# Sixteen sequences through two layers: maxima spread over other stages, half of the output projection moved, normalisation finished on ScalarE

**Profile.** How to read it: one execution, slowest core, us unless ns; L and a number is a source line. 1 busy time by engine, 2 the same in 40 slices (tenths; PEclk the granted TensorE clock), 3 DMA queues, 4 the chain that set the end, 5 groups by cost and what they waited for, 6 DMA issues and landing times.

```text
span 7706.2 us, 118054 instructions
## 1 busy us (share of the span) xinstructions
PE 6764.0 (88%) x33024; PEld 3444.7 (45%) x33024; DVE 5199.9 (67%) x11161; ACT 3680.9 (48%) x4999; POOL 1174.4 (15%) x1680
## 2 busy tenths in 40 slices
PE   7699898988989889898898988989889898898988
PEld 5245263452634536354363543535335363452633
DVE  5656667666675766856668566685766767666674
ACT  3353634536345363543645446354454544536345
POOL 1012021120211202012020120201202021120211
PEclk9799998998989999999999989999899999999989
DMA  1302102020120201102011030110301103011030
GB/s 41 52 7 38 21 24 41 7 48 11 26 38 7 49 16 31 28 7 49 16 35 24 7 53 12 35 24 7 57 8 35 24 7 57 7 38 21 14 50 7
DMA packets 141832, 207.99 MB, mean 27 GB/s; under 512 B 30192, under 2 KB 74224, under 8 KB 141168
## 3 DMA queue, kind: packets, MB, share of 16 engines
q1 hardware_dynamic: 141168, 199.78, 14.4%
HBM read 136.76 MB, written 58.72 MB: 25 GB/s over the span
## 4 chain that ended last, share of the span: by engine, by line
PE 49%; issue 24%; DVE 13%; POOL 7%; ACT 5%; DMA 1%; DVEq 1%; SPq 0%; POOLq 0%; ACTq 0%
PE banks L1100 13%; PE bank L1286 11%; PE bank L1257 10%; DVE neg L1019 8%; PE bank L1100 6%; PE banks L1318 4%; PE banks L1274 3%; POOL r L674 3%; ACT r L793 3%; PE banks L1107 2%; POOL ln_s L658 1%; POOL xs L663 1%; POOL xf L668 1%; PE bank L1107 1%; POOL ln_s L656 1%
## 5 line engine op out<-in xcount | busy, mean ns | idle before, releaser
L1019 DVE TENSOR_REDUCE neg<-bank 128x1 f32<-128x512 f32 x4096 | 2632.2, 685 | 560.3 <-PE bank L1257 516.5
L793 ACT ACTIVATE r<-banks 128x1024 f32<-128x1024 f32 x2048 | 2008.6, 1022 | 1368.2 <-PE banks L1274 1363.0
L1257 PE MATMUL bank<-k_stack,q_own 48*128 48x512 f32 x3072 | 848.0, 548 | 466.3 <-DVE neg L1019 313.9
L1286 PE MATMUL bank<-r,v_aug 128*32 128x512 f32 x8192 | 1202.7, 663 | 12.0 <-ACT r L793 10.0
L1257 PEld LDWEIGHTS bank<-k_stack,q_own 48*128 48x128 f32 x3072 | 317.4, 202 | 1406.8 <-DVE neg L1019 1146.0
L656 POOL TENSOR_TENSOR ln_s<-ln_s,cols 128x1 f32<-128x1 f32 x512 | 129.4, 253 | 4394.7 <-DVE ln_s L891 4394.7
L1274 PE MATMUL banks<-q_own,k_stack 50*128 50x512 f32 x3072 | 679.4, 470 | 46.1 <-ACT r L793 33.2
L1305 PE MATMUL banks<-r_a,w_f 128*128 128x512 f32 x1024 | 538.4, 646 | 73.3 <-DVE r L1063 72.9
L1100 PE MATMUL bank<-r 128*128 128x130 f32 (+1 forms) x3072 | 570.1, 312 | 13.0 <-DVE r L940 12.2
L1318 PE MATMUL banks<-w_f,r 128*128 128x256 f32 x2048 | 531.2, 396 | 29.7 <-DVE r L1063 19.7
L1100 PE MATMUL banks<-r_b,w_in 128*128 128x512 f32 x1024 | 497.5, 631 | 16.5 <-ACT r_b L720 10.1
(11 more groups left out here) (145 smaller groups left out, 8572.9 us busy)
## 6 DMA issues: line engine op xcount, KB each, us to landing
q_own<-q_scratch SPq DMA_DIRECT2D x576, 128.0 KB, 9.0
q_scratch<-q_parts SPq DMA_DIRECT2D x16, 2048.0 KB, 10.4
q_late<-q_scratch SPq DMA_DIRECT2D x192, 128.0 KB, 6.4
xs<-x SPq DMA_DIRECT2D x64, 256.0 KB, 3.5
out<-xf SPq DMA_DIRECT2D x32, 512.0 KB, 3.0
k_stack<-k_scratch SPq DMA_DIRECT2D x96, 128.0 KB, 7.0
k_scratch<-k_parts SPq DMA_DIRECT2D x16, 512.0 KB, 4.9
q_own<-m_parts SPq DMA_DIRECT2D x384, 8.0 KB, 1.9
```

The source lines that it names most:

```text
L793: a(probs[:, 4 * (c % 2) + h, :], ps03[:, lo:lo + 2, :].rearrange("p a n -> p (a n)"), ACT.Exp, scale=1.0 / HD ** 0.5).then_inc(S["p"], 1)
L1019: v.tensor_reduce(neg2[:, n, r:r + 1], src, AX.X, ALU.max, negate=True).then_inc(S["mx"], 1)
L1257: mm(bank[plan[key + (r,)][0][0]], q_buf[slot][rows, h, t * P:(t + 1) * P], k_stack[rows, u // 2, :], start=True, stop=True).then_inc(fill ...
L1286: last = mm(bank[7][32 * h:32 * h + 32, :], v_aug[:, TT * r + c, u // 2, :], probs[:, 4 * (c % 2) + h, r * HALF:(r + 1) * HALF], start=(c ...
```

**Timings so far.**

| | before |
|---|---|
| median of 3 runs | 7705.88 us (7702.33 to 7710.66) |
| the profiled execution, its own time | 7707.89 us |
| its span in the profile | 7706.2 us |
| TensorE busy | 6764.0 us (88%) |
| VectorE busy | 5199.9 us (67%) |
| ScalarE busy | 3680.9 us (48%) |
| GpSimd busy | 1174.4 us (15%) |
| mean granted clock of TensorE | 0.94 |

**Task.**

```python
def _L0_attn_ref(x, ...):                   # H, DK = 8, 64; elu(u) + 1 is phi
    S = g4 * S + jnp.einsum('bhi,bhj->bhij', kt, vt)
    z = g3 * z + kt
    num = jnp.einsum('bhij,bhi->bhj', S, qt)
    den = jnp.sum(z * qt, axis=-1, keepdims=True) + EPS
    ...
def _reference_tuple_inner(x, ...):         # L0 feed forward
    r = jax.nn.sigmoid(xr @ W_r.T); out = r * (jnp.square(jax.nn.relu(xk @ W_k.T)) @ W_v.T)
    ...
def _L1_attn_ref(x, ...):                   # 16 heads of 16, 4 key/value heads
    scores = jnp.einsum('bghnd,bhsd->bghns', q, k)
    attn = jax.nn.softmax(scores / SCALE, axis=-1)
    out = jnp.einsum('bghns,bhsd->bghnd', attn, v)
    return out @ Wo + bo
def _L1_ffn_ref(x, ...):                    # 1024 hidden
    q = hidden + quantum_phase * (w_imag * jnp.sin(theta + hidden * 0.1)) * 0.1
    return relu(q) @ W2 + b2
x = _layernorm(x + ...)                     # after each of the four
```

**Modification.** It makes these edits, each of them in one diff:

- units are numbered so that unit `u` has key/value head `u % 4` and half `u // 4` of the queries (before: `u // 2` and `u % 2`);
- the maxima of units 0, 1 and 2 (`WIDE = 3`) are spread over the feed forward and reduced in one VectorE operation over two banks; those of units 3 to 7 are spread over the attention up to shortly before unit 7. Second parts of `mt` and `tr` on VectorE get keys of their own, `ml` and `dv`, up to four keys later;
- `at` and `wo` of tokens 0 to 511 stand between the score groups of units 4 to 7;
- queries and keys go to DRAM and back in two halves, one after each half of the projections;
- the last operation of each normalisation is an activation on ScalarE; GpSimd makes its bias and scale columns;
- in the first attention the queries are no longer kept with zeros beside them: the scores use 64 rows of the array per head, values lose their zero window, and the decay of the state is multiplied on GpSimd.

```diff
-    o.append(("stack",))
+        o.extend([("pv", h), ("bo", h), ("stack", h)])
...
-    merge(ff[start:middle], maxima(0))
-    o.extend(ff[middle:middle + 2] + [("mt", 0)])
-    merge(ff[middle + 2:], maxima(1))
+    merge(ff[start:], spread(range(WIDE)))
+
+    first_half = {(KV, 3): [("at", 0, 0)], (KV + 1, 0): [("at", 0, 1)], (KV + 1, 2): [("wo", 0)]}
+    first_half.update({(KV + 2 + n // 3, 0 if n == 3 else 2 * n - 2): [("wo", n), ("nb", 3, n - 1)] for n in range(1, TT)})
...
-        merge(main[at + 3:end], maxima(u + 2) if u + 2 < NU else [])
+    end = main.index(("s", NU - 1, 0, 0)) - 8
+    merge(main[:end], spread(range(WIDE, NU)))
...
-    o.extend(("at", h, k) for h in range(2) for k in range(KD))
-    for t in range(NT):
+    o.extend(("at", 1, k) for k in range(KD))
+    for t in range(TT, NT):
...
-                g, j = u // 2, u % 2
+                g, j = u % KV, u // KV
...
+                        if u < WIDE:
+                            lo = plan[key][0][0] - 4
+                            full(dve, b, key)
+                            last = v.tensor_reduce(neg[:, u % 2, n:n + 1], ps47[:, lo:lo + 2, :].rearrange("p a n -> p (a n)"),
+                                                   AX.X, ALU.max, negate=True).then_inc(S["mx"], 1)
...
-                        g.tensor_tensor(ln_s[:, n % 2, 8:9], v, minus_half, ALU.pow).then_inc(S["ln_rstd"], 1)
+                        g.tensor_tensor(ln_s[:, n % 2, 8:9], v, minus_half, ALU.pow).then_inc(S["ln_pow"], 1)
+                        g.tensor_tensor(ln_s[:, n % 2, 11:12], ln_s[:, n % 2, 10:11], ln_s[:, n % 2, 6:7], ALU.subtract).then_inc(S["ln_pow"], 1)
+                        pool.wait_ge(S["ln_pow"], at(b, "ln_pow", 2 * n + 2))
+                        g.tensor_tensor(ln_s[:, n % 2, 12:13], ln_s[:, n % 2, 11:12], ln_s[:, n % 2, 8:9], ALU.mult).then_inc(S["ln_rstd"], 1)
...
+                        a((xs if key[1] < 2 else xf)[:, n % 8, :], ln_x[:, n % 2, :], ACT.Identity, bias=ln_s[:, n % 2, 12:13],
+                          scale=ln_s[:, n % 2, 8:9]).then_inc(S["ln_done"], 1)
...
-                        v.tensor_scalar((xs if key[1] < 2 else xf)[:, n % 8, :], ln_x[:, n % 2, :], ln_s[:, n % 2, 6:7], ln_s[:, n % 2, 8:9],
-                                        ALU.subtract, ALU.mult).then_inc(S["ln_done"], 1)
...
-                            product(bank[plan[sub][0][0]][:, 0:2 * P].rearrange("p (e n) -> p e n", e=2),
-                                    [(KT[:, p, c * P:(c + 1) * P], Qbd[:, p, :, c * P:(c + 1) * P])]).then_inc(fills(sub), 1)
+                                rows, p = slice(64 * e, 64 * e + 64), 2 * pp + j
+                                last = product(bank[4 + e][:, j * P:(j + 1) * P], [(KT[rows, p, cs], Qf[rows, p, cs])])
...
-                            terms = [(Am[:, p, e * P:(e + 1) * P], Vz[:, c, p, e * WIN:(e + 2) * WIN]) for e in range(2)]
+                                last = mm(o[:, (2 * j + e) * WIN:(2 * j + e + 1) * WIN], Am[:, p, e * P:(e + 1) * P], Vz[:, c, p, e * WIN:(e + 1) * WIN],
+                                          start=(e == 0 and not carried), stop=True, skip_group_check=True)
...
+                            pool.wait_ge(S["state"], at(b, "state", n - 1))
+                            g.tensor_tensor(faded[:, pp, :, :], state[:, c % 2, 2 * pp:2 * pp + 2, :],
+                                            c_pow[:, 2 * pp:2 * pp + 2].unsqueeze(2).to_broadcast([P, 2, 2 * WIN]),
+                                            ALU.mult).then_inc(S["faded"], 1)
```

More of the change, by code:

```diff
@@ L28 @@
 SLOTS = 6
+WIDE = 3
 MX_START = 10
@@ L128, in maxima, with spread @@
         return [("mx", u, n) for n in range(GR * TT)]
+    def spread(units):
+        keys = []
+        for u in units:
+            keys.extend(maxima(u))
+            if u - 1 in units:
+                keys.insert(len(keys) - GR * TT + 2, ("mt", u - 1))
+        return keys + [("mt", units[-1])]
     ff = feed_forward_order()
-    pieces = [i for i, key in enumerate(ff) if key[0] in ("h0", "h", "w20", "w2p", "w2")]
-    start, middle = pieces[MX_START], pieces[len(pieces) // 2 + MX_START // 2]
+    start = [i for i, key in enumerate(ff) if key[0] in ("h0", "h", "w20", "w2p", "w2")][MX_START]
     o.extend(ff[:start])
-    merge(ff[start:middle], maxima(0))
-    o.extend(ff[middle:middle + 2] + [("mt", 0)])
-    merge(ff[middle + 2:], maxima(1))
+    merge(ff[start:], spread(range(WIDE)))
+    first_half = {(KV, 3): [("at", 0, 0)], (KV + 1, 0): [("at", 0, 1)], (KV + 1, 2): [("wo", 0)]}
+    first_half.update({(KV + 2 + n // 3, 0 if n == 3 else 2 * n - 2): [("wo", n), ("nb", 3, n - 1)] for n in range(1, TT)})
     main = []
@@ L145, in sequence_order @@
                     main.append(("av", *last, h // 2))
[L146 to L154, removed]
-        merge(main[at + 3:end], maxima(u + 2) if u + 2 < NU else [])
-        at = end
-    o.extend(main[at:] + [("av", NU - 1, TT - 1, 0), ("av", NU - 1, TT - 1, 1), ("ot", NU - 1), ("tr", NU - 1)])
-    o.extend(("at", h, k) for h in range(2) for k in range(KD))
-    for t in range(NT):
+                if u:
+                    main.extend({(0, 3): [("ot", u - 1)], (1, 1): [("tr", u - 1)]}.get((c, h), []))
+                if h == 0:
+                    main.extend(first_half.get((u, c), []))
+    end = main.index(("s", NU - 1, 0, 0)) - 8
+    merge(main[:end], spread(range(WIDE, NU)))
+    o.extend(main[end:] + [("av", NU - 1, TT - 1, 0), ("av", NU - 1, TT - 1, 1), ("ot", NU - 1), ("tr", NU - 1)])
+    o.extend(("at", 1, k) for k in range(KD))
+    for t in range(TT, NT):
         o.append(("wo", t))
-        if 0 < t < NT - 1:
+        if t < NT - 1:
             o.append(("nb", 3, t - 1))
+    for first, second in (("mt", "ml"), ("tr", "dv")):
+        for u in range(NU):
+            i = at = o.index((first, u)) + 1
+            taken = 0
+            while i < len(o) and i < at + 4:
+                taken += {"mx": 2, "mt": 1, "tr": 1, "at": 1, "wo": 1}.get(o[i][0], 0)
+                if taken > 2 or o[i] == ("at", 1, 0):
+                    break
+                i += 1
+            o.insert(i, (second, u))
     return o
@@ L226, in plan_banks @@
         n = n_late if part == "last" else 0
-        m = 0
+        m = w = 0
         plan = {}
@@ L234, in plan_banks @@
             if k == "a":
-                subs = [(key[:3] + (2 * key[3] + j,), [4 + j]) for j in range(2)]
+                subs = [(key + (e,), [4 + e]) for e in range(2)]
             elif k == "u":
-                subs = [(key[:3] + (2 * key[3] + j,), [(n + j) % 4]) for j in range(2)]
-                n += 2
+                subs = [(key, [n % 4])]
+                n += 1
             elif k == "o":
                 subs = [(key, [6 + key[3]])]
+            elif k == "mx" and key[1] < WIDE:
+                subs = [(key, [4 + w % 4, 5 + w % 4])]
+                w += 2
+            elif k == "mt" and key[1] < WIDE:
+                subs = [(key, [4 + w % 4])]
+                w += 2
             elif k == "mx":
@@ L407, in program @@
         state = sb("state", [P, 2, NP0, 2 * WIN])
-        q_own = sb("q_own", [P, 4, GR, HALF], F32R)
-        q_buf = [q_own[:, i] for i in range(4)] + [r4_view(f"q_late{i}", [P, GR, HALF], 2048 * i)[:] for i in range(2)]
+        faded = sb("faded", [P, 2, 2, 2 * WIN])
+        q_own = sb("q_own", [P, 2, GR, HALF], F32R)
+        q_buf = [r2_view("q_first", [P, GR, HALF])[:], r3_view("q_second", [P, GR, HALF])[:], q_own[:, 0], q_own[:, 1]]
+        q_buf += [r4_view(f"q_late{i}", [P, GR, HALF], 2048 * i)[:] for i in range(2)]
         k_stack = sb("k_stack", [P, KV, HALF], F32R)
@@ L419, in program @@
         ln_s = sb("ln_s", [P, 2, 16])
-        ps = [ctx.enter_context(nc.psum_tensor(f"bank{b}", [P, HALF], F32)) for b in range(4, 8)]
+        ps47 = ctx.enter_context(nc.psum_tensor("bank", [P, 4, HALF], F32))
         ps03 = ctx.enter_context(nc.psum_tensor("banks", [P, 4, HALF], F32))
         plan = plans["loop"]
-        bank = [ps03[:, i, :] for i in range(4)] + [t[:, :] for t in ps]
+        bank = [t[:, i, :] for t in (ps03, ps47) for i in range(4)]
         order_of = {}
@@ L444, in given_back @@
                 return "phi", 2 * (key[1] * NP0 + key[2]) + (k == "k") + 1
-            if k in ("a", "u"):
-                return {"a": "am", "u": "state"}[k], (key[1] * TT + key[2]) * NP0 + key[3] + 1
+            if k == "a":
+                return "am", (key[1] * TT + key[2]) * NP0 + 2 * key[3] + key[4] + 1
+            if k == "u":
+                return "state", 2 * (key[1] * TT + key[2]) + key[3] + 1
             if k == "o":
@@ L559, in turn @@
                     if key[0] == "stack":
[L561 to L572, removed]
+                        h = key[1]
+                        cut = slice(h * HALF, (h + 1) * HALF)
+                        sp.wait_ge(S["parts"], at(b, "parts", 3 * (h + 1)))
```

(84 more changed lines are left out.)

146 lines of the change are left out of this document (63 added, 83 removed).

**Estimate beforehand.** In the second attention VectorE was taken to set the pace during maxima, ScalarE near the end. 15 + 8 + 7 + 5 - 7 = 28 us a turn, 448 over 16 turns, gave 7258, rounded up to 7275 us (7120 to 7430).

**After the run.** Slower: a run takes 0.76% more time than it did.

The kernel after the change took 7759.64 us (median of 4 runs, 7756.23 to 7770.39) beside 7704.10 us for the kernel before: a ratio of 1.0076, 95% interval 1.0058 to 1.0093. It became slower by 0.8%, where 5.6% faster was forecast.

A forecast was written before the change was run, and what follows sets the result against it.

The forecast's parts named there:

- Splitting the trip through DRAM should take most of the 8.6 us: Second attention's queries: moving them through DRAM in halves removes most of TensorE's 8.6 us wait, counted as 7 us a turn.
- The attention gets about 15 us shorter: Second attention: moving a third unit's maxima out takes 20.6 us off VectorE; ScalarE then sets the pace, about 15 us less a turn.
- The feed forward grows by about 7 us: Feed forward: 20 us more VectorE work, less what wide reductions and moved normalisations spare, so about 7 us longer a turn.
- The tail gives about 8 us: Last exponential to next sequence's first transposes, 15.3 us: half the tiles and an early half-input load take about 8 us off.
- The first attention saves 5 us: First attention, TensorE nearly full: scores in half the rows and narrower values save some 5 us of 17.8 us and neighbours.
- The strongest way to the other side: Normalisations and state updates wait for GpSimd, stalling ScalarE and TensorE 30 us a turn or more, near 7740 us; slower: 0.03.

**Why the prediction was wrong.**

The kernel after the change took 7759.6 us, slower by 0.8%, and I had forecast 7275 us, between 7120 and 7430 us, with a chance of only 0.03 that it would become slower. The main cause is the order of the transfers after the projections. The change splits the trip of queries and keys through DRAM into halves and, on the one queue, issues 24 transfers that bring the queries of the first half back before it stores the second half's keys. The keys' store starts 9.9 us after its data is ready and takes 15.2 us more. ScalarE may not begin the second feed forward until then, since it overwrites the memory of these keys, and it stood still 22.1 us a turn (2.0 us before). With that order alone turned round, so that the keys leave first, the kernel took 7482.5 us, 3.0% faster than before the change.

- **"Splitting the trip through DRAM should take most of the 8.6 us" (7 us gained).** This step failed, with the wrong sign. I read a row that showed TensorE waiting for the queries and asked only how much earlier the queries come. I did not ask what now stands behind them. Instead of 7 us less, the feed forward was 17 us a turn longer than with the keys first (122.3 against 105.4 us). With the keys first TensorE's wait for the queries was 1.7 us instead of 8.6 us, so the wait that I wanted to remove could be removed.
- **The attention gets about 15 us shorter, as a third unit's reductions leave VectorE and ScalarE sets the pace throughout.** The first half held: the stage fell from 194.7 to 175.0 us, 19.7 us, close to the 20.6 us that one unit's reductions cost, and with two units in the feed forward instead of three it took 195.4 us again. The second half did not: in a stretch of 20 us in which maxima were still taken, ScalarE was busy for 14.54 us and TensorE for 18.56 us. I had also put the stage at 165 us, which was too short by 30 us. That the 15 us came near was luck in part.
- **The feed forward grows by about 7 us.** Too little: with only two units' maxima there it was 16.5 us shorter (105.8 against 122.3 us). I had counted VectorE's work alone and put the third unit's scores on TensorE at nothing; they are 13.6 us of TensorE's work in this stage, beside 18.0 us of VectorE's, and the stage grew by about as much. With the keys first it was 7.9 us longer than before the change (105.4 against 97.5 us), and this includes the shorter wait for the queries.
- **The tail gives about 8 us.** It gave 1.8 us (15.2 to 13.4). From the last value products to the first of the output projection 5.4 us passed before and 7.0 us after: a chain of copy, transposes, reciprocal and transposes again that half the tiles do not shorten. Besides, the granted clock over the tail was 0.75 instead of 1.00, and the 16 records of the projection took 5.92 us, while 32 had taken 7.07 us. With the normalisations back on VectorE the clock over the tail was 1.00, and it still took 12.1 us.
- **The first attention saves 5 us.** It was hidden, not absent. The first layer with the projections grew by 3.3 us with the normalisations on ScalarE. With them back on VectorE it took 162.9 us, 4.0 us less than before the change, and 2.3 us less with the keys first as well.
- **The strongest way to the other side, stalls of ScalarE's order behind GpSimd.** I had described this as a loss of 30 us a turn or more that would end near 7740 us. It was a real loss, but of about 9 us a turn: with the last operation of the normalisations back on VectorE the kernel took 7614.6 us instead of 7759.6 us. That the measured time lies near 7740 us is a coincidence, since the larger loss was the queue's. This one was about a third of what the two edits gave back, and I gave it no place in the sum. It costs because it stands in ScalarE's order, not because the chain over GpSimd is longer: with GpSimd's columns kept and only VectorE waiting for them the kernel took 7627.8 us. The other half of this step, state updates that wait for GpSimd, shows as 9.6 us of VectorE's waiting a turn, and no run takes it out.

With both losses taken out, keys first and normalisations on VectorE, the kernel took 7326.0 us, 0.951 of the kernel before. One turn was 22.5 us shorter than before the change, where I had forecast 28 us: the attention 21.4 us, the first layer 2.3 us and the tail 2.6 us less, the feed forward 3.8 us more. The rest of the sum was thus near in total only because an attention term that was too small offset feed-forward and tail terms that were too favourable. What stays open is how the normalisations' 145 us divide: no run separates ScalarE's waiting from the 0.6 us of each moved operation, nor from the granted clock; the clock was 0.98 in the first layer with them on ScalarE and 1.00 with them on VectorE, and no run holds the clock fixed.

**What to carry to other kernels.**

When a transfer is split or moved forward to come earlier, list what is queued behind it on the same queue and who waits for that. Bulk loads for later belong behind the small store that frees memory or feeds the next stage. An operation moved to an engine with idle time is not free if it waits there for a slow producer: in a fixed order everything behind it waits as well, so look at what stands next in that engine's order, not at its busy share. And a removed wait is only a gain if the next need for the same late data is further away: with the shared memory taken out, the 22.1 us wait came back as one of 16.9 us on another engine, and the kernel took 7740.0 us instead of 7759.6 us.

**What the runs showed of the hardware.**

- The 24 query transfers (128 KB each, from DRAM into 16 partitions each) kept the DMA engines full and moved only 131 to 138 GB/s on average, while in the same phase the slices with the query stores, which come from 128 partitions, reached 386 to 412 GB/s. The row of the kernel after, from the keys' projection on:

```profile
GB/s 46 198 169 386 400 352 280 128 147 111 113 128 145 133 142 128 142 128 137 128 147 140 130 142 133 140 130 140 133 142 147 128 142 133 145 128 219 412 398 412
```

  (40 equal slices of 3036 to 3070 us.) The Trainium skill (SBUF — State Buffer, "Door 1: The DMA port swizzle") gives 104 GB/s for a transfer that reaches 16 partitions, since these lie on 4 of the 16 ports. The trace agrees in kind, with a value that is somewhat higher, 131 to 138 GB/s; here transfers to different groups of 16 partitions follow each other closely.
- A reduction over 1024 columns in two neighbouring PSUM banks took 1223 ns, against 2 x 685 ns for two of 512. So about 147 ns are saved for each pair, or 7 us of VectorE a turn.
- The normalisation's last operation on 128x256 took 595 to 598 ns on ScalarE, and 410 to 537 ns on VectorE once it was back there (the means of its groups).
- In the kernel after, TensorE did nothing from 3052.7 us to 3072.7 us. The granted clock had been 1.00 from 3043.4 to 3053.3 us, while TensorE was busy; it was 0.50, the lower of its two levels (1.2 GHz), before the engine took up work again and in its first microseconds, and came back to the upper level within the 4 us behind them (length, busy time of TensorE, of its weight loads, of VectorE, ScalarE and GpSimd, granted clock, DMA share, GB/s):

```profile
3066.00:3068.50 2.50, 0.00 (x0) 0.00 (x0) 0.00 (x0) 0.00 (x0) 0.00 (x0) 0.50 1.02 275
...
3072.00:3076.00 4.00, 3.32 (x4) 1.50 (x5) 2.05 (x4) 3.33 (x6) 2.73 (x3) 0.50 0.01 1
3076.00:3080.00 4.00, 4.00 (x11) 1.16 (x9) 3.05 (x5) 2.63 (x6) 1.14 (x2) 0.98 0.00 0
```
